# Expert tiles of two 128-slot parts, with half of the strip loads moved to another queue

### What is the reference?

```python
xn = _layernorm(x)
# attention: q, k, v per head, softmax(q k^T * scale) v, then @ Wo + bo
# experts:
logits = (x @ gate_w + gate_b) / TEMP              # x is xn here
topk_vals, topk_idx = jax.lax.top_k(logits, 2)
gate_probs = softmax(where(keep, logits, -inf))
h = gelu(einsum('bsd,edf->bsef', x, w1) + b1)      # 128 -> 512, 8 experts
expert_out = einsum('bsef,efd->bsed', h, w2) + b2  # 512 -> 128
out = layernorm(einsum('bse,bsed->bsd', gate_probs, expert_out))
x = x + attention(xn) + out
```

### What does the change do?

A tile still has 256 slots, but is now two parts of 128 slots, each with an expert of its own. Each expert's slots are padded to 128 instead of 256, so a group needs 20, 36 and 20 tiles instead of 23, 39 and 23, 76 in all instead of 85, and `SHARE` is lowered in nine blocks. Each part loads its own weights (152 loads instead of 85), into a ring of 7 buffers instead of 4. The up projection, GELU and the eviction run once for each part, on 128 columns. Slots lie in DRAM by part, so a tile's slots are read and written in rows of 512 bytes. The upper two planes of the strips are no longer loaded by ScalarE's queue in the max half but by SyncE in the softmax half of the block before. `load_num` comes at step 2 instead of step 1. Two buffers were made smaller for the room: `mT` holds one side, and `z` lies in `fin`.

```diff
+TS, SUB, SUBS = 2 * P, P, 2
-TILES = tuple(2 * n * P // TS + E - 1 for _, n in GROUPS)
+TILES = tuple(-(-(2 * n * P // SUB + E - 1) // SUBS) for _, n in GROUPS)
-SHARE = (0, 6, 6, 6, 5, 7, 7, 7, 7, 7, 7, 7, 7, 6, 0, 0)
+SHARE = (0, 5, 5, 5, 5, 7, 6, 6, 6, 6, 7, 6, 6, 6, 0, 0)
-WB, XB, YB, YG = 4, 6, 4, 3
+WB, XB, YB, YG = 7, 6, 4, 3
...
-        mT = sb("mT", [H // 2, 2, BLK], F32R)
+        mT = sb("mT", [H // 2, BLK], F32R)
...
-            def load_w(q):
-                sp.wait_ge(te_ready, group_of(q) + 1)
-                if q >= WB:
-                    sp.wait_ge(y_done, q - WB + 1)
-                expert = sp.value_load(te[0:1, q:q + 1], min_val=0, max_val=E - 1)
-                sp.dma_start(w_buf[:, q % WB, :], wrec[bass.ds(expert, 1), :, :].rearrange("e p r -> p (e r)")
-                             ).then_inc(w_loaded[q % WB], 16)
+            def load_w(part):
+                sp.wait_ge(te_ready, group_of(part // SUBS) + 1)
+                if part >= WB:
+                    sp.wait_ge(y_done, (part - WB) // SUBS + 1)
+                expert = sp.value_load(te[0:1, part:part + 1], min_val=0, max_val=E - 1)
+                sp.dma_start(w_buf[:, part % WB, :], wrec[bass.ds(expert, 1), :, :].rearrange("e p r -> p (e r)")
+                             ).then_inc(w_loaded[part % WB], 16)
...
             def after_tile(q):
...
-                if q + WB < NTILE:
-                    load_w(q + WB)
+                for part in range(SUBS * q + WB, min(SUBS * q + WB + SUBS, SUBS * NTILE)):
+                    load_w(part)
...
+            def load_upper(b):
+                sp.wait_ge(q_stored, 48 * b + 48)
+                sp.wait_ge(k_stored, 48 * b + 48)
+                if b >= 2:
+                    sp.wait_ge(soft_scored, UNITS * (b - 1))
+                for j in range(4):
+                    for strips, src in ((Qs, q_dram), (Ks, k_dram)):
+                        sp.dma_start(strips[32 * j:32 * j + 24, b % 2, PL // 2:PL, :].bitcast(F32), src[j][:, PL // 2:PL]
+                                     ).then_inc(upper_loaded, 16)
...
                     if i <= len(qs) - 1:
                         after_tile(qs[i - 1])
-                    if i == 1:
+                    if i == 2:
                         load_num(b - 1)
...
                 if len(qs):
                     after_tile(qs[-1])
+                if b + 1 < NB:
+                    load_upper(b + 1)
...
-                    act.dma_start(strips[32 * j:32 * j + 24, b % 2, :, :].bitcast(F32), src[j]).then_inc(qk_loaded, 16)
+                    act.dma_start(strips[32 * j:32 * j + 24, b % 2, 0:PL // 2, :].bitcast(F32), src[j][:, 0:PL // 2]).then_inc(qk_loaded, 16)
...
             def gelu(q):
-                act.wait_ge(w_loaded[q % WB], 16 * (q // WB + 1))
+                for part in (SUBS * q, SUBS * q + 1):
+                    act.wait_ge(w_loaded[part % WB], 16 * (part // WB + 1))
...
-                    nc.scalar.activation(h[:, q % 2, c, :], c_ps[:, c // 2, c % 2 * TS:(c % 2 + 1) * TS], ACT.Gelu,
-                                         bias=w_buf[:, q % WB, B1 + c:B1 + c + 1]).then_inc(gelu_done, 1)
+                    for i in range(SUBS):
+                        last = nc.scalar.activation(h[:, q % 2, c, i * SUB:(i + 1) * SUB],
+                                                    c_ps[:, c // 2, c % 2 * TS + i * SUB:c % 2 * TS + (i + 1) * SUB], ACT.Gelu,
+                                                    bias=w_buf[:, (SUBS * q + i) % WB, B1 + c:B1 + c + 1])
+                    last.then_inc(gelu_done, 1)
...
             def up(q, c_free):
                 pe.wait_ge(xgT_ready, q + 1)
-                pe.wait_ge(w_loaded[q % WB], 16 * (q // WB + 1))
+                for part in (SUBS * q, SUBS * q + 1):
+                    pe.wait_ge(w_loaded[part % WB], 16 * (part // WB + 1))
...
-                    last = nc.tensor.matmul(c_ps[:, c // 2, c % 2 * TS:(c % 2 + 1) * TS], w_buf[:, q % WB, c * P:(c + 1) * P],
-                                            xgT[:, q % 2, :], start=True, stop=True)
+                    for i in range(SUBS):
+                        last = nc.tensor.matmul(c_ps[:, c // 2, c % 2 * TS + i * SUB:c % 2 * TS + (i + 1) * SUB],
+                                                w_buf[:, (SUBS * q + i) % WB, c * P:(c + 1) * P], xgT[:, q % 2, i * SUB:(i + 1) * SUB],
+                                                start=True, stop=True)
...
-                expert = pe.value_load(te[0:1, q:q + 1], min_val=0, max_val=E - 1)
+                experts = [pe.value_load(te[0:1, at:at + 1], min_val=0, max_val=E - 1) for at in (SUBS * q, SUBS * q + 1)]
```

More of the change, by code:

```diff
@@ L31 @@
 NT = NB * T
-TS = 2 * P
+TS, SUB, SUBS = 2 * P, P, 2
 GROUPS = ((0, 16), (16, 32), (48, 16))
@@ L38 @@
 NMAX = max(n for _, n in GROUPS)
-TILES = tuple(2 * n * P // TS + E - 1 for _, n in GROUPS)
+TILES = tuple(-(-(2 * n * P // SUB + E - 1) // SUBS) for _, n in GROUPS)
 TILE0 = tuple(sum(TILES[:g]) for g in range(NG))
 NTILE = sum(TILES)
-KMAX = NMAX * P // TS
+KMAX = NMAX * P // SUB
 PAD = NMAX // 2
 BIG = 1.0e30
-SHARE = (0, 6, 6, 6, 5, 7, 7, 7, 7, 7, 7, 7, 7, 6, 0, 0)
+SHARE = (0, 5, 5, 5, 5, 7, 6, 6, 6, 6, 7, 6, 6, 6, 0, 0)
 FIRST = tuple(sum(SHARE[:b]) for b in range(NB + 1))
@@ L131, in max_order, with first_upper @@
     return early + [n for n in range(UNITS) if n not in early]
+def first_upper(b):
+    return next(n for n in max_order(b) if n >= UNITS // 2)
 def build(nc, x, wq, bq, wk, bk, wv, bv, wl, wlp, bl, blp, wo, bo, gate_w, gate_b, w1, b1t, w2, b2t,
@@ L180, in build @@
         thr = sb("thr", [P, KMAX])
-        tno = sb("tno", [P, max(TILES)])
+        tno = sb("tno", [P, SUBS * max(TILES)])
         half = sb("half", [P, 16])
@@ L197, in build @@
         xres = sb("xres", [P, T, D])
-        z = sb("z", [P, NT, E])
         m1, m2, dm = sb("m1", [P, NT]), sb("m2", [P, NT]), sb("dm", [P, NT])
@@ L206, in build @@
         ahead = sb("ahead", [P, E, E])
-        te_f = sb("te_f", [P, max(TILES)])
-        te = sb("te", [P, NTILE], I32)
+        te_f = sb("te_f", [P, SUBS * max(TILES)])
+        te = sb("te", [P, SUBS * NTILE], I32)
         dest_f = sb("dest_f", [P, NMAX, 2])
@@ L228, in build @@
         upto = fin[:, 3:5, :, :].rearrange("p c t (n e) -> p (c t n) e", e=E)
+        z = fin[:, 5, :, :].rearrange("p t (n e) -> p (t n) e", e=E)
         s_ps = ps("s_ps", [P, 2, 2, BLK])
@@ L263, in build @@
         strips_set, ones_stored = sem("strips_set"), sem("ones_stored")
-        q_stored, k_stored, qk_loaded = sem("q_stored"), sem("k_stored"), sem("qk_loaded")
+        q_stored, k_stored, qk_loaded, upper_loaded = sem("q_stored"), sem("k_stored"), sem("qk_loaded"), sem("upper_loaded")
         max_scored, soft_scored, max_done = sem("max_scored"), sem("soft_scored"), sem("max_done")
@@ L317, in load_xg @@
                 rows = slice((q - TILE0[g]) * TS, (q - TILE0[g] + 1) * TS)
-                sp.dma_start(xg[:, q % XB, :, :].rearrange("p u d -> p (u d)"),
-                             xs_dram[SLOTS[g]][rows, :].rearrange("(p u) d -> p (u d)", u=2)).then_inc(xg_loaded[q % XB], 16)
+                sp.dma_start(xg[:, q % XB, :, :], xs_dram[SLOTS[g]][rows, :].rearrange("(u p) d -> p u d", u=2)
+                             ).then_inc(xg_loaded[q % XB], 16)
             def after_tile(q):
@@ L324, in after_tile @@
                 rows = slice((q - TILE0[g]) * TS, (q - TILE0[g] + 1) * TS)
-                sp.dma_start(y_dram[g][rows, :].rearrange("(p u) d -> p (u d)", u=2),
-                             ysb[:, q % YB, :, :].rearrange("p u d -> p (u d)")).then_inc(y_stored[q % YB], 16)
+                sp.dma_start(y_dram[g][rows, :].rearrange("(u p) d -> p u d", u=2), ysb[:, q % YB, :, :]
+                             ).then_inc(y_stored[q % YB], 16)
                 if q + XB < NTILE and (g > 0 or group_of(q + XB) == 0):
                     load_xg(q + XB)
-                if q + WB < NTILE:
-                    load_w(q + WB)
+                for part in range(SUBS * q + WB, min(SUBS * q + WB + SUBS, SUBS * NTILE)):
+                    load_w(part)
             def store_hl(strips, t, src, stored):
@@ L340, in store_q @@
                     sp.wait_ge(qk_loaded, STRIPS * b)
+                if b > 1:
+                    sp.wait_ge(upper_loaded, STRIPS * (b - 1))
                 store_hl(q_dram, q_hl, (0, 0, 1), q_stored)
@@ L352, in load_first_qk @@
                         sp.dma_start(strips[32 * j:32 * j + 24, 0, :, :].bitcast(F32), src[j]).then_inc(qk_loaded, 16)
+            def load_upper(b):
[7 more added lines that the diff above has]
+                                     ).then_inc(upper_loaded, 16)
             def store_m(b, side):
                 sp.wait_ge(mT_ready, 2 * b + side + 1)
-                sp.dma_start(m_dram[side], mT[:, side, :].bitcast(F32)).then_inc(m_stored[side], 16)
+                sp.dma_start(m_dram[side], mT[:, :].bitcast(F32)).then_inc(m_stored[side], 16)
             def load_m(b, side):
```

(31 more changed lines are left out.)

### Where does the old version spend its time?

One profiled execution on the slowest core, in us unless ns is written; L12 is line 12 of the kernel. 1 busy time (PEld: TensorE's weight loads), 2 busy tenths in 40 slices (PEclk: granted clock), 3 DMA queues, 4 the chain that ended last, 5 costly groups with the idle time before them and its releaser, 6 DMA issues.

```text
span 961.2 us, 19762 instructions
## 1 busy us (share of the span) xinstructions
PE 820.3 (85%) x7149; PEld 589.2 (61%) x7149; DVE 633.6 (66%) x1254; ACT 483.9 (50%) x779; POOL 363.7 (38%) x368
## 2 busy tenths in 40 slices
PE   4468799887999889999999999999989998776775
PEld 4455486755867567585767768585866757433333
DVE  7675546676467745666666566656758879766773
ACT  4305456555564645646465665646555563323333
POOL 3471100037266200775405010105445176742433
PEclk9557898999899899999999999999999999655557
DMA  8875583765646548585765738386765857153212
GB/s 271 258 218 186 162 224 120 236 201 163 178 149 175 135 122 207 160 249 174 181 170 160 203 108 234 108 200 195 177 163 151 232 152 197 44 143 59 63 46 64
DMA packets 109822, 159.49 MB, mean 166 GB/s; under 512 B 20016, under 2 KB 60592, under 8 KB 109728
## 3 DMA queue, kind: packets, MB, share of 16 engines
q1 hardware_dynamic: 79328, 105.11, 38.4%
q10 hardware_dynamic: 22208, 36.33, 14.6%
q0 software_dynamic: 8192, 16.79, 6.2%
HBM read 94.87 MB, written 65.36 MB: 167 GB/s over the span
## 4 chain that ended last, share of the span: by engine, by line
PE 58%; DVE 25%; issue 9%; ACT 2%; DMA 2%; ACTq 2%; SPq 1%; POOL 0%; DVEq 0%; POOLq 0%
PE ab_ps L1398 15%; PE c_ps L1385 14%; PE ab_ps L1352 9%; DVE mx L958 8%; PE s_ps L1339 4%; PE s_ps L1317 3%; DVE o_sb L980 3%; PE ab_ps L1199 2%; PE c_ps L1317 2%; PE ab_ps L1201 2%; PE ab_ps L1306 2%; ACTq L739 2%; PE ab_ps L1362 2%; PE ab_ps L1200 2%; DVE ysb L972 1%
## 5 line engine op out<-in xcount | busy, mean ns | idle before, releaser
L685 ACT ACTIVATE prob<-s_ps 128x1024 f32<-128x1024 f32 x256 | 253.4, 1024 | 190.9 <-PE s_ps L1339 190.9
L958 DVE TENSOR_REDUCE mx<-s_ps 128x4 f32<-128x1024 f32 x146 | 171.3, 1216 | 56.2 <-PE s_ps L1317 56.1
L678 ACT ACTIVATE h<-c_ps,w_buf 128x256 f32<-128x256 f32 x340 | 136.5, 471 | 138.9 <-PE c_ps L1385 138.7
L1398 PE MATMUL ab_ps<-w_all,h 128*128 x1360 | 177.9, 287 | 9.3 <-DVE mT L966 6.3
L1385 PE MATMUL c_ps<-xgT,w_buf 128*128 128x256 f32 x680 | 167.5, 390 | 15.9 <-ACT xgT L669 9.4
L1398 PEld LDWEIGHTS ab_ps<-w_all,h 128*128 128x128 f32 x1360 | 166.9, 200 | 16.1 <-issue 15.2
L1352 PE MATMUL ab_ps<-prob,V 128*16 128x256 f32 x2048 | 152.0, 419 | 3.1
L1385 PEld LDWEIGHTS c_ps<-xgT,w_buf 128*128 128x128 f32 x680 | 124.9, 194 | 37.0 <-ACT xgT L669 12.6
L958 DVE TENSOR_REDUCE mx<-c_ps 128x4 f32<-128x1024 f32 x110 | 134.3, 1221 | 17.3 <-PE c_ps L1317 16.7
L522 POOL DMA_INDIRECT xs_dram<-xn,dest x128 | 123.7, 967 | 47.0 <-issue 37.3
L550 POOL TENSOR_TENSOR num<-num,rden 128x512 f32<-128x512 f32 x15 | 19.1, 1274 | 323.5 <-DMA rden<-r_dram 289.7
(11 more groups left out here) (166 smaller groups left out, 854.3 us busy)
## 6 DMA issues: line engine op xcount, KB each, us to landing
w_buf<-wrec SPq DMA_DIRECT2D x85, 322.0 KB
q_dram<-q_hl SPq DMA_DIRECT2D x48, 256.0 KB
k_dram<-k_hl SPq DMA_DIRECT2D x48, 256.0 KB
Qs<-q_dram ACTq DMA_DIRECT2D x60, 192.0 KB
Ks<-k_dram ACTq DMA_DIRECT2D x60, 192.0 KB
xg<-xs_dram SPq DMA_DIRECT2D x85, 128.0 KB, 5.1
y_dram<-ysb SPq DMA_DIRECT2D x85, 128.0 KB
xs_dram<-yg ACTq DMA_DIRECT2D x10, 512.0 KB, 5.2
```

The lines of the kernel that those rows point to most:

```text
L678: nc.scalar.activation(h[:, q % 2, c, :], c_ps[:, c // 2, c % 2 * TS:(c % 2 + 1) * TS], ACT.Gelu, bias=w_buf[:, q % WB, B1 + c:B1 + c + 1] ...
L685: nc.scalar.activation(prob[:, n % PSLOTS], s_ps[:, n % 2], ACT.Exp, scale=SCALE).then_inc(exp_done, 1)
L958: nc.vector.tensor_reduce(mx[:, 2 * s:2 * s + 2, 4 * g + j:4 * g + j + 2].rearrange("p u j -> p j u"), banks.rearrange("p j (u k) -> p j u ...
L1398: last = nc.tensor.matmul(b_ps[:, u * P:(u + 1) * P], h[:, q % 2, c, u * P:(u + 1) * P], w2_all[:, bass.ds(expert, 1), c, :].rearrange("p ...
```

### How fast was the old version?

| | before |
|---|---|
| time, median of 3 | 965.72 us (960.98 to 970.56) |
| profiled execution: time, span | 962.97 us, 961.2 us |
| TensorE busy | 820.3 us (85%) |
| VectorE busy | 633.6 us (66%) |
| ScalarE busy | 483.9 us (50%) |
| GpSimd busy | 363.7 us (38%) |
| DMA | 159.49 MB, mean 166 GB/s |
| chain that ended last | PE 58%, DVE 25%, issue 9% |

### What did the forecast say?

The prediction took TensorE to set the pace in the thirteen max halves that carry expert tiles. Its sum was 965.7 - 24 (tiles) + 9 (narrower up projection) + 44 (waits) = 995 us, range 945 to 1030.

### Did it help?

New time over old: 1.0788, so slower.

The kernel after takes 1045.56 us (median of 4, 1037.69 to 1048.48) against 965.99 us before (960.98 to 970.56): the ratio is 1.0788, 95% interval [1.0718, 1.0857]. It is 7.9% slower, on the side that was forecast and outside the range. The profiled execution spans 1046.0 us against 961.2.

What follows compares the result with a forecast made beforehand.

Steps and rivals of the forecast that it cites:

- nine tiles removed: In the thirteen max halves, nine of 85 tiles go; at 2.7 us a tile they are worth 24 us.
- the narrower up projection: In the max halves, up projection streams 128 columns under every weight instead of 256; 76 tiles cost 9 us more.
- new waits: In the max halves, waits from the weights' shorter lead, overlapped by the denominators' wait: 3.4 us for each of 13, 44 us.
- the gain of fewer tiles: In the max halves, 24 us off for tiles and 9 us on for narrower columns; 951 us without new waits.
- the time without new waits: Whole kernel: 951 us; the strongest case to the other side, counting only tiles and columns, ends near 948 us.
- The weights' lead: In a max half, the fourth tile's up projection can be up to 5 us late, and again two tiles on.
- The denominators: In the max halves, issued about 5 us later; reciprocal precedes third tile's eviction; wait overlaps the weights' wait, nothing added.
- The upper planes: Strip loads leave ScalarE's queue and have a whole softmax half to land; nothing counted for them.

### Why was the prediction right in its direction and wrong in its size?

**The main cause.** The change puts two transfers on SyncE's queue too late. One is the denominators, moved behind the second tile. The other is the second weight part of each tile: in a ring of 7 part buffers its load goes out only when the tile three before it is done, where in a ring of 8 both parts go out when the tile four before it is done. Either of them left in keeps most of the loss: with 8 weight buffers and only the denominators late the kernel was 5.9% slower than before, with 7 buffers and only the weights late 4.8%, with both late 7.9%, with neither 0.5%. (The smaller slot and result rings that made room for the eighth buffer cost nothing that could be told from noise.)

**The sum.** The forecast was 966 us, less 24 for nine tiles removed, plus 9 for the narrower up projection, plus 44 for new waits: 995. Measured were 1046, and with both waits undone 970. So the waits cost 7.4%, 72 us by the ratios and 76 by the medians, where 44 stood, and the gain of fewer tiles without them was nothing (0.5% slower, its interval touching zero) where 15 us stood. Of the 51 us missed, about 30 are the denominators and 20 the gain that did not come; the weights alone were near the 44. (The prediction gives the time without new waits as 951 us and again as 948; its terms make 951.)

**The weights' lead: right in kind and about in size.** The prediction said that one of a tile's two weight parts has a step less of lead, so that an up projection would wait for it twice in a half. TensorE waits for weights 26 times, two for each of 13 halves on average (block 8 has three), 40.7 us in all: 1.6 us a wait, where up to 5 us was allowed for. With the denominators early, the time above that of 8 buffers was 42 us, 3.3 a half, where 3.4 was taken.

**The denominators: the step that failed.** The prediction had their load about 5 us later and the reciprocal ahead of an eviction that TensorE needs, which is what the timeline shows (3.51 us of waiting in one half, 41.1 us in 13). But it then said that this wait overlaps the first and added nothing. It overlaps only in part: alone it made the kernel before 2.9% slower, and the kernel after with 8 weight buffers 5.4% (its ratio to before rose from 1.005 to 1.059); on top of the late weights it cost 3.1% (1.048 to 1.079), which is 30 us, or 2.3 us in each of 13 halves. The timeline of one half shows two ways in which it adds: TensorE's next down projection waits for the eviction behind the reciprocal (1.47 us), and SyncE waits for the same eviction before it sends the next weights, whose up projection then waits 2.91 us. That these two make up the whole 30 us is not shown.

**What was left out: the clock.** After some of the gaps TensorE runs for a while at the lower of its two clock levels (1.2 and 2.4 GHz). Over block 2's softmax half the granted clock was 0.72 on average after the change and 1.00 before; from 206 to 219 us, behind a wait of 3.19 us, it was 0.51, and sixteen matmuls took 3.78 us there that take 2.05 elsewhere. For the same 7523 instructions TensorE was busy 839.2 us in the kernel after and 803.1 us in the one without the two waits. These 36 us come beside the waits themselves, though not all of them lie on the path, and they compare one execution of each: over the whole span the granted clock was 0.850 to 0.860 in the four executions of the kernel after, and 0.851 to 0.911 in ten of the kernel without the two waits. The Trainium skill ("TensorE: Matmul & The Clock Gate", HAM oscillation) tells of a kernel in which a wait for a transfer between two groups of matmuls makes the next group start at the lower clock. The traces here agree in part: in the kernel after, nine of TensorE's ten longest waits ahead of a group of sixteen (1.92 to 3.19 us) were followed by a group of 2.62 to 3.78 us instead of 2.05, but with the denominators early only two of eight waits of 1.97 to 3.00 us were. What decides it is not shown.

The rows of the softmax halves of block 2, before, after and with the two waits taken away (span, busy PE, PEld, DVE, ACT, POOL, clock, DMA share, GB/s). Since the half has five tiles after the change and six before, the marks that bound the stretch come a step earlier in the last two, so the lengths compare only between the last two:

```profile
197.20:226.50 29.30, 24.81 (x274) 16.14 (x272) 21.03 (x37) 17.72 (x19) 15.73 (x16) 1.00 0.64 195
```

```profile
204.20:246.80 42.60, 35.42 (x293) 24.07 (x294) 29.41 (x52) 17.70 (x19) 19.05 (x20) 0.72 0.59 174
```

```profile
191.10:226.90 35.80, 28.38 (x292) 19.33 (x291) 25.37 (x42) 17.70 (x20) 17.80 (x19) 0.90 0.70 207
```

**The gain of fewer tiles: used up by a cost that the sum lacked.** A tile was priced at 2.7 us, from a half with six against one with seven. With the two waits undone, block 8 with one tile less took 52.8 us from one max half's start to the next, against 53.9 before: 1.1 us less. But blocks 4, 5 and 10, with the same number of tiles in both kernels, took 58.9, 57.1 and 55.6 us against 55.7, 54.9 and 54.3. So at an equal number of tiles a block costs 1.3 to 3.3 us more, of which the sum had under 1 us for the narrower up projection. From the start of block 1 to the start of block 13 the times are equal (678 us against 679) with nine tiles fewer. TensorE's busy time did fall, from 820.3 to 803.1 us; its idle time rose by 19 us. Most of that is one new wait, ahead of the down projection, for which the profile shows no releaser ("issue"). Before, and with the two waits undone (us, times, longest):

```profile
PE ab_ps L1398 <- issue: 1.2, 3, 0.7
```

```profile
PE ab_ps L1430 <- issue: 16.9, 27, 1.2
```

In block 8 the down projection begins 0.71 us late at the first tile of the half and 0.67 at the last. It now reads two experts' numbers beforehand instead of one, and GELU takes 2.18 us a tile instead of 1.62; which of them makes the wait was not tried.

**The upper planes: counted as nothing, worth 4%.** With both waits undone, putting these planes back on ScalarE's queue made the kernel 4.2% slower (its ratio to before rose from 1.005 to 1.047): weight loads then landed after 6.2 us in the median instead of 3.9, and ScalarE spent 0.77 us on each strip load. Which of the two costs more was not tried. The prediction saw the traffic leave and gave it no price.

### What carries over to other kernels?

When a ring is cut into smaller parts, count the lead of the last part that each consumer needs, in steps, and not the bytes in the ring: 8 half-tile buffers instead of 7 were worth 5% with the denominators early, and 2% with them late (1.079 to 1.059). When a load moves later in a queue that also waits for results, follow it to its consumer and ask what stands behind that consumer on its engine; here an operation of 0.55 us stood ahead of an eviction for which both TensorE and the queue itself waited. Price two late transfers on one such loop together: taking away either alone gives back only part.

### What did the runs show that was not expected?

- SyncE takes 1.53 us from the start of one weight load to the end of the next behind it, where one load took 0.35: about 0.8 us lies between the two, in which it reads the second part's expert number. The load after them starts that much later, which is part of why the denominators went out 3.7 us after the result's store.
- A wait on TensorE can cost more than its length. With the denominators late, the sixteen matmuls behind waits of 1.9 to 3.2 us took 2.6 to 3.8 us instead of 2.05 nine times in ten; with only the weights late it was two times in eight.
- Up projections on 128 columns cost 155.1/1216 = 128 ns a record in the kernel without the two waits, against 246 ns on 256 columns, so twice the matmuls on half the columns cost TensorE almost nothing (2.04 us a tile against 1.97).
